# Attention output projection with the low passes packed into one product

## What was changed

The output projection runs two products for each head, not three. The first is oT_hi x wo_hi over all 128 partitions, as before. The second has mixed operands: partitions 0 to 63 of oT_mix hold oT - oT_hi, against the full-value weights rounded to fp32r (w_mix = raw - 0), and partitions 64 to 127 hold the heads' rows of oT again, against the weights' low part (w_mix = raw - rounded raw). The low rows' own low part is left out. ScalarE makes the second half of oT_mix by one more activation a step; GpSimd makes the first half. For the weights, ScalarE writes wo_low, the rounded weights times a column of zeros (first half) and ones (second), and GpSimd subtracts it from the raw weights.

```diff
# TensorE, last quarter of a step
                             pe.wait_ge(olo_done, at(olo_done, m, 1, it))
+                            pe.wait_ge(omix_done, at(omix_done, m, 1, it))
...
-                            for i, (q, (op, wp)) in enumerate((q, ps) for q in range(G) for ps in PASSES):
-                                ins = pe.matmul(shared[:, 0:D], oT_parts[op][:, q, :], wo[group(m) % 2][wp][:, q, :],
-                                                start=i == 0, stop=i == 3 * G - 1)
+                            w_hi, w_mix = wo[group(m) % 2]
+                            for q in range(G):
+                                pe.matmul(shared[:, 0:D], oT_hi[:, q, :], w_hi[:, q, :], start=q == 0, stop=False)
+                                ins = pe.matmul(shared[:, 0:D], oT_mix[:, q, :], w_mix[:, q, :],
+                                                start=False, stop=q == G - 1)
# ScalarE, second quarter
-                            a.activation(oT_parts[0][:, :, :], oT[:, :, :], ACT.Copy).then_inc(ohi_done, 1)
+                            a.activation(oT_hi[:, :, :], oT[:, :, :], ACT.Copy).then_inc(ohi_done, 1)
+                            a.activation(oT_mix[HD:P, :, :], oT[0:HD, :, :], ACT.Copy).then_inc(omix_done, 1)
# ScalarE, once a group (and before the first step)
+                def split_hi(part, parity):
+                    ins = a.activation(w.parts[part][parity][0][:, :, :], w.raw[part][:, :, :], ACT.Copy)
+                    if part:
+                        ins = a.activation(w.wo_low[:, :, :], w.raw[1][:, :, :], ACT.Copy, scale=c.low_half[:, :])
+                    ins.then_inc(w.hi_done[part], 1)
# VectorE, before it writes oT
                                 v.wait_ge(olo_done, at(olo_done, m - 1, 1, it))
+                                v.wait_ge(omix_done, at(omix_done, m - 1, 1, it))
# GpSimd
-                        g.tensor_tensor(oT_parts[1][:, :, :], oT[:, :, :], oT_parts[0][:, :, :].bitcast(F32),
+                        if real(m - 1, it):
+                            g.wait_ge(op_done, at(op_done, m - 1, 1, it))
+                        g.tensor_tensor(oT_mix[0:HD, :, :], oT[0:HD, :, :], oT_hi[0:HD, :, :].bitcast(F32),
                                         ALU.subtract).then_inc(olo_done, 1)
...
-                            hi, lo = w.parts[part][grp % 2]
+                            hi, lo = (w.wo_low if part else w.parts[part][grp % 2][0]), w.parts[part][grp % 2][1]
```

More of the change, by code:

```diff
@@ L67, in __init__ @@
         self.ident16 = sb("ident16", [P, P], BF16)
+        self.low_half = sb("low_half", [P, 1])
         self.causal16 = sb("causal16", [P, P], BF16)
@@ L253, in attention @@
              "at_rt", "at_rtev", "at_s", "at_max", "at_exp", "at_t0", "at_t1", "at_phi0", "at_phi1", "at_plo",
-             "at_pv", "at_norm", "at_op", "at_add", "at_rec", "at_sum", "at_hi", "at_ohi", "at_olo"]
+             "at_pv", "at_norm", "at_op", "at_add", "at_rec", "at_sum", "at_hi", "at_ohi", "at_olo", "at_omix"]
     (proj_done, rope_done, v_hi_done, v_copied, split_done, qt_done, qt_evac, kt_done, kt_evac, rt_done, rt_evac,
      s_done, max_done, exp_done, t0_done, t1_done, phi0_done, phi1_done, plo_done, pv_done, norm_done, op_done,
-     add_done, rec_done, sum_done, hi_done, ohi_done, olo_done) = (c.sem(x) for x in names)
+     add_done, rec_done, sum_done, hi_done, ohi_done, olo_done, omix_done) = (c.sem(x) for x in names)
     per_step = {s: 1 for s in (proj_done, rope_done, v_hi_done, v_copied, split_done, qt_done, qt_evac, kt_done,
-                               kt_evac, rt_done, rt_evac, norm_done, op_done, add_done, rec_done, sum_done, pv_done, ohi_done, olo_done)}
+                               kt_evac, rt_done, rt_evac, norm_done, op_done, add_done, rec_done, sum_done, pv_done, ohi_done, olo_done, omix_done)}
     per_step.update({s: 4 for s in (s_done, max_done, exp_done, t0_done, phi0_done)})
@@ L283, in attention @@
         oT = sb("oT", [P, G, P])
-        oT_parts = [sb(f"oT_{part}", [P, G, P], F32R) for part in ("hi", "lo")]
+        oT_hi = sb("oT_hi", [P, G, P], F32R)
+        oT_mix = sb("oT_mix", [P, G, P], F32R)
         group, tile = (lambda n: GROUP_TILE[n % STEPS][0]), (lambda n: GROUP_TILE[n % STEPS][1])
@@ L454, in _ @@
             def _(a):
+                def split_hi(part, parity):
[3 more added lines that the diff above has]
+                    ins.then_inc(w.hi_done[part], 1)
                 for part in range(2):
                     a.wait_ge(w.loaded[part], count(w.loaded[part], 16))
-                    a.activation(w.parts[part][0][0][:, :, :], w.raw[part][:, :, :], ACT.Copy).then_inc(w.hi_done[part], 1)
+                    split_hi(part, 0)
                 def step(n, it):
@@ L497, in step @@
                                     a.wait_ge(w.loaded[part], w.at(w.loaded[part], g, 16, it))
-                                    a.activation(w.parts[part][g % 2][0][:, :, :], w.raw[part][:, :, :],
-                                                 ACT.Copy).then_inc(w.hi_done[part], 1)
+                                    split_hi(part, g % 2)
                         if h == 2 and real(n + 1, it):
@@ L585, in _ @@
                 for part in range(2):
-                    hi, lo = w.parts[part][0]
+                    hi, lo = (w.wo_low if part else w.parts[part][0][0]), w.parts[part][0][1]
                     g.wait_ge(w.hi_done[part], count(w.hi_done[part], 1))
@@ L1459, in __init__ @@
                       for name, shape in zip(names, shapes)]
+        self.wo_low = c.sb("wo_low", [P, G, D], F32R)
         self.rope = c.sb("rope", [P, 2, NT, HD])
@@ L1471, in __init__ @@
         self.loaded, self.hi_done, self.lo_done = ring.loaded, ring.hi_done, ring.lo_done
-        self.rope, self.rope_loaded = ring.rope, ring.rope_loaded
+        self.rope, self.rope_loaded, self.wo_low = ring.rope, ring.rope_loaded, ring.wo_low
         self.rope_dram = dram[name + "_rope"]
@@ L1524, in _ @@
                 def _(v):
+                    v.memset(c.low_half[0:HD, :], 0.0)
+                    v.memset(c.low_half[HD:P, :], 1.0)
                     v.wait_ge(first_loads, 48)
```

## The program it belongs to

```python
HQ, HKV, HD = (32, 8, 64)
q = _rope((x @ Wq.T).reshape(B, L, HQ, HD))
k = _rope((x @ Wk.T).reshape(B, L, HKV, HD))
v = (x @ Wv.T).reshape(B, L, HKV, HD)
attn = jnp.einsum('bkgqd,bkld->bkgql', qh, kh) * SCALE
p = jax.nn.softmax(jnp.where(causal, attn, -jnp.inf), axis=-1)
out = jnp.einsum('bkgql,bkld->bkgqd', p, vh)
return out @ Wo.T
```

## The kernel as it stood

| | |
|---|---|
| median of the timed runs | 3332.74 us |
| span of the profiled execution | 3345.9 us |
| TensorE matmul busy (PE) | 2988.4 us, 89% |
| VectorE busy (DVE) | 2210.2 us, 66% |
| ScalarE busy (ACT) | 1765.1 us, 53% |
| GpSimd busy (POOL) | 1241.3 us, 37% |
| output products (L431), three passes | 768 each; 304, 284 and 283 ns mean |
| TensorE idle ahead of them, for oT_lo (L595) | 16.0 us |
| oT_lo on GpSimd (L595) | 192 times, 1280 ns mean |
| one split of the output weights on ScalarE (L498) at 1742.47 us | 1.07 us, then 1.10 us idle |

### Its profile

The page is one execution under the profiler, slowest core; times in us unless marked ns, Lnnn a source line. Parts: engine busy times, 40 slices in busy tenths (PEclk is TensorE's granted clock), DMA queues, the critical chain, the costliest instruction groups (busy, mean ns, idle before and its releaser), DMA issues. The chain is left out here.

```text
span 3345.9 us, 56200 instructions
## 1 busy us (share of the span) xinstructions
PE 2988.4 (89%) x18450; PEld 2468.2 (74%) x18450; DVE 2210.2 (66%) x4564; ACT 1765.1 (53%) x3989; POOL 1241.3 (37%) x1399
## 2 busy tenths in 40 slices
PE   5799689999999889979999999977999999997998
PEld 3466477777777778867777777766777777776887
DVE  5554467676777656666767777766767767774666
ACT  3222166666666533326666666655656656663333
POOL 1565344344444212224444344324344444431221
PEclk9676599999999989979999999997999999997999
DMA  1000000000000011100000000000000000001110
GB/s 45 1 1 0 29 12 12 13 6 13 12 7 1 5 53 47 47 29 12 12 13 12 7 12 7 1 18 17 12 13 12 8 13 12 1 1 38 48 47 32
DMA packets 16243, 57.07 MB, mean 17 GB/s; under 512 B 2016, under 2 KB 4960, under 8 KB 15968
## 3 DMA queue, kind: packets, MB, share of 16 engines
q1 hardware_dynamic: 15968, 53.59, 4.8%
HBM read 52.54 MB, written 1.05 MB: 16 GB/s over the span
## 5 line engine op out<-in xcount | busy, mean ns | idle before, releaser
L467 ACT ACTIVATE pT_hi<-banks 128x384 fp32r<-128x384 f32 (+3 forms) x768 | 360.5, 469 | 762.4 <-PE banks L363 760.4
L595 POOL TENSOR_TENSOR oT_lo<-oT,oT_hi 128x512 fp32r<-128x512 f32 x192 | 245.7, 1280 | 1283.7 <-ACT oT_hi L490 1283.7
L526 DVE TENSOR_TENSOR pT_lo<-banks,pT_hi 128x384 fp32r<-128x384 f32 (+3 forms) x768 | 401.4, 523 | 473.3 <-ACT pT_hi L467 467.7
L363 PE MATMUL banks<-ident,prob 128*128 128x128 f32 x3456 | 528.2, 280 | 136.7 <-ACT prob L477 84.7
L375 PE MATMUL banks<-kT,qT 128*128 128x512 f32 (+3 forms) x2304 | 606.6, 372 | 1.7 <-ACT kT L503 1.7
L363 PEld LDWEIGHTS banks<-ident,prob 128*128 128x128 f32 x3456 | 393.2, 141 | 281.0 <-DVE pT_lo L526 84.9
L537 DVE TENSOR_REDUCE nmax<-banks 128x1 f32<-128x768 f32 (+7 forms) x768 | 574.5, 748 | 25.2 <-PE banks L378 20.8
L477 ACT ACTIVATE prob<-banks,nmax 128x768 f32<-128x768 f32 (+7 forms) x768 | 573.6, 747 | 3.9 <-DVE nmax L537 3.9
L375 PEld LDWEIGHTS banks<-kT,qT 128*128 128x128 f32 x2304 | 384.0, 194 | 40.3 <-issue 2.8
L443 PE MATMUL banks<-pT_hi,v 128*128 128x512 f32 x864 | 342.5, 396 | 0.3 <-ACT rec_rows L509 0.2
L446 PE MATMUL banks<-pT_lo,v 128*128 128x512 f32 x864 | 341.7, 395 | 0.0
(11 more groups left out here) (195 smaller groups left out, 6689.8 us busy)
## 6 DMA issues: line engine op xcount, KB each, us to landing
w_raw<-in_experts SPq DMA_DIRECT2D x32, 768.0 KB, 4.3
wo_raw<-in_ffn_wo SPq DMA_DIRECT2D x16, 512.0 KB, 3.3
wqkv_raw<-in_ffn_wqkv SPq DMA_DIRECT2D x16, 384.0 KB, 3.1
wo_raw<-in_attn_wo SPq DMA_DIRECT2D x8, 512.0 KB, 3.3
wqkv_raw<-in_attn_wqkv SPq DMA_DIRECT2D x8, 384.0 KB, 3.1
mb_w_in<-in_w_in SPq DMA_DIRECT2D x1, 1344.0 KB, 7.7
x_res<-in_x SPq DMA_DIRECT2D x1, 1024.0 KB, 5.4
rope<-in_ffn_rope SPq DMA_DIRECT2D x2, 512.0 KB, 3.8
```

The lines of the kernel that those rows point to most:

```text
L363: ins = pe.transpose(pt[bank][:, j * P:(j + 1) * P], prob[i2][:, jj * P:(jj + 1) * P], c.ident[:, :])
L467: a.activation(pT_hi[n2 % 2][:, 0:tiles, h2, :], turned(bank, tiles), ACT.Copy).then_inc(phi0_done, 1)
L526: v.tensor_tensor(pT_lo[n2 % 2][:, 0:tiles, h2, :], turned(bank, tiles), pT_hi[n2 % 2][:, 0:tiles, h2, :].bitcast(F32), ALU.subtract).then ...
L595: g.tensor_tensor(oT_parts[1][:, :, :], oT[:, :, :], oT_parts[0][:, :, :].bitcast(F32), ALU.subtract).then_inc(olo_done, 1)
```

## A guess before measuring

TensorE, the busiest engine in the attention loops, and its waits for ScalarE's exponential were taken to set the time. -97 + 100 - 5 us, plus a few us of starts, gave about no change: 3331 us, range 3292 to 3358 us.

## Measured

Slower: a run takes 1.2% more time than it did.

The changed kernel takes 3376.53 us (median of 4 runs, 3374.67 to 3379.48) against 3330.17 us for the kernel before on the same chip (4 runs, 3327.53 to 3348.33): 46 us more by the medians. The ratio is 1.0121 with a 95% interval of 1.0089 to 1.0154, which makes it 40 us. The profiled execution of before took 3348.33 us and is the slowest of its runs, so its span is a poor measure of the difference; what follows compares steps and waits inside the attentions.

What follows compares the result with a forecast made beforehand.

Steps and rivals of the forecast that it cites:

- Four output products fewer give 0.50 us a step, 97 us in all: TensorE, attention steps: twelve output products take 1.51 us, 0.126 us each; four fewer save 97 us over 3 x 64 steps.
- ScalarE has no slack between the oT_hi copy and the exponential of the second head: ScalarE runs there without a gap and TensorE's last-quarter transposes wait for the exponential, so the added 0.52 us lengthens that wait.
- The new copy costs 0.52 us: ScalarE, directly behind the oT_hi copy: the added pass over 512 columns takes that copy's start-to-start time, 0.52 us.
- The term of 100 us in the sum: Attention steps: the new copy's 0.52 us comes through as a longer TensorE wait, 100 us in 192 steps.
- The half width "should not make it shorter": ScalarE's new copy: using half the partitions should not bring its price below 0.52 us.
- About 5 us hidden in the wait for GpSimd's part: TensorE's present wait for oT_lo, 16.0 us in all, can hide at most that much delay; perhaps 5 us is hidden.
- The weights' second pass falls into idle time, GpSimd's half stays at 1280 ns: Output weights: about 1.07 us in each of 24 groups falls into idle ScalarE time; GpSimd's half-partition subtraction stays at 1280 ns.
- each way that it weighed: Strongest other way: in half the steps, last-quarter waits do not move with the pass, giving 3283 us; faster by over 1%: 0.24.

## Looking back

### Why the prediction was wrong

The forecast was no change, 3331 us, with a range of 3292 to 3358 us. The change made the kernel slower: 3376.53 us against 3330.17 us, ratio 1.0121 (1.0089 to 1.0154). The main cause is the extra ScalarE copy of each step. It is written to partitions 64 to 127 and holds the chain to the exponential for 0.80 us instead of the forecast 0.52 us, and TensorE waits for that exponential in each step. Added alone to the kernel before, this copy cost 148 us (3482.56 against 3334.95 us); left out of the changed kernel, it left a gain of 98 us (3246.41 against 3344.44 us).

- **Four output products fewer give 0.50 us a step, 97 us in all: right.** The distance from start to start was the right price: the products of one step went from 1.51 to 1.02 us, and on average over the steps they took 0.47 us less, 90 us in 192. The sum of the durations would have said 4 x 0.28 = 1.12 us a step.
- **ScalarE has no slack between the oT_hi copy and the exponential of the second head, so the new copy comes through whole: right.** The idle time of TensorE ahead of the transposes rose from 136.7 to 277.8 us, and the distance between the last score products of the third and the fourth quarter rose by 0.78 us on average, out of 0.80 us that the copy took.
- **The new copy costs 0.52 us, as the oT_hi copy does from its start to the next start: this step failed.** It takes 0.80 us. The oT_hi copy overlapped what followed it in the kernel before: a duration of 0.64 us at a distance of 0.52 us. The new copy lets neither neighbour overlap: 0.67 us from oT_hi to it and 0.65 us from it to the next, 1.32 us where there had been 0.52 us. The term of 100 us in the sum was thus 0.78 x 192 = 150 us. With the copy made over all 128 partitions instead, the distances were 0.52 us each, and the kernel ran level with the one before (3340.93 against 3344.44 us), which is the result that was forecast. With 64 partitions read from and written to the same rows 64 to 127 it was not faster but slower (3415.5 us), so the shift between partitions is not the reason.
- **The half width "should not make it shorter": right, and not enough.** The duration stayed at 0.63 us. What changed was the overlap, and by the rows it goes with the partition at which the copy starts and not with its width. In the Mamba layer of the kernel before, a copy over partitions 0 to 63 starts 0.10 us before the full-width activation ahead of it ends, while one over partitions 64 to 127 is followed only 0.02 us after its end. So the profile before held the warning; the prediction priced the copy by a neighbour that starts at partition 0. No run tested the start partition alone.
- **About 5 us hidden in the wait for GpSimd's part: right in kind, too small.** The wait's idle time went from 16.0 to 9.6 us, and the stretch from the last score product to the output products shrank by 0.06 us a step, 12 us in 192.
- **The weights' second pass falls into idle time, GpSimd's half stays at 1280 ns: right.** The second pass took 1.16 us and filled the stretch, for the next activation follows it at once where 1.10 us had been idle; GpSimd's half took 1268 ns. The kernel with both of them and without the per-step copy lost nothing against the gain of the products (98 us measured, 94 us by 192 times 0.49 us).

The prediction gave a time more than 1% slower a chance of 0.16 and named nothing that could bring it about: each way that it weighed made the copy's price smaller, none larger.

The Trainium skill, page "ScalarE: Activation LUTs", section "What ACT_TABLE_LOAD costs", puts an activation of N columns with immediate operands at 186 ns + 0.833 N ns and says that back-to-back ones overlap by about 93 ns. For the oT_hi copy of the kernel before, this case agrees in kind: it took 0.64 us over 512 columns, and the next began 0.12 us before its end. For the copy written from partition 64 on it does not: the overlap was nil on both sides.

The measured parts add up. In a step the wait for the exponential grew by 0.78 us, the output products took 0.47 us less, the stretch ahead of them 0.06 us less and all else 0.02 us less: 0.22 us before rounding, 43 us in 192 steps. Measured were 46 us by the medians and 40 us by the ratio. Moved behind the exponential, the same copy freed the transposes (idle 139.3 us), but the output products then waited for its result (69.5 us idle ahead of them), and the kernel took 3358.12 us against 3344.44 us: in that place too the copy ends later than TensorE needs it. Making the copy on another engine was not tried.

### What to carry to other kernels

Price an added instruction by the distance from start to start in the stretch where it goes, and look in the whole trace for a row of the same shape on the same partitions: a neighbour's distance holds only as long as the instructions overlap as it did. An activation that starts at another partition than its neighbours deserves suspicion. An engine that is busy for half of the span can still be without slack between two points; if it feeds the busiest engine there, what is added comes through almost whole in every step (0.78 us of 0.80 us here), and a saving on the busy engine must first pay for it. An operand packed to save products must be built by someone, so count the building on its own chain before the saving.

### What the runs showed that I had not expected

- A ScalarE copy of 512 columns over 64 partitions takes as long as one over 128 (0.63 against 0.64 us). Written to partitions 64 to 127 it does not overlap its neighbours on either side, while a full-width copy in its place overlaps by 0.12 us on each. That is 0.28 us for each such copy between two activations that start at partition 0. Half width is not what does it: in the Mamba layer a 64-partition copy on partitions 0 to 63 overlaps the full-width activation ahead of it by 0.10 us. No row shows a full-width activation directly behind such a copy.
- With the copy's source moved from partitions 0-63 to 64-127, the exponential behind it lost its overlap too, 0.13 us a step, though full-width copies that read banks lie between. It reads nmax from partition 0 on, and the last read from a tile had started at partition 64. With the copy's source at partition 0 that exponential overlaps. So inputs seem to act as outputs do; this is a reading of the rows, not tested by a run of its own.
- The idle column of TensorE can miss short waits between matmuls: with the copy moved, the output products of the step shown began 0.14 us later than at the gap of 0.04 us in the changed kernel, at a PE shown as busy.
